# Second-layer weights in the first layer's place, aggregation in three PSUM banks, and the first second-layer tile moved ahead of the last query tile's turn

**Profile.** The page is one execution under the profiler, slowest core; times in us unless marked ns, Lnnn a source line. Parts: engine busy times, 40 slices in busy tenths (PEclk is TensorE's granted clock), DMA queues, the critical chain, the costliest instruction groups (busy, mean ns, idle before and its releaser), DMA issues.

```text
span 326.5 us, 6134 instructions
## 1 busy us (share of the span) xinstructions
PE 287.8 (88%) x2260; PEld 178.6 (55%) x2260; DVE 241.8 (74%) x484; ACT 164.2 (50%) x336; POOL 37.5 (11%) x42
## 2 busy tenths in 40 slices
PE   0499999899999999999999789999891889999990
PEld 0445545556556559455554445556551367777760
DVE  3999466788888869778878864458877437888881
ACT  3323356777644443467577754455333056566520
POOL 0002000000000000000000000000000333766432
PEclk9999999999999999999999999999997679999998
DMA  7841040121200002123224242216812242444410
GB/s 260 296 166 34 0 125 13 57 67 64 66 0 0 3 2 72 58 66 102 92 68 124 68 130 64 66 64 241 275 66 65 66 131 68 137 131 153 140 53 0
DMA packets 17309, 29.84 MB, mean 91 GB/s; under 512 B 3627, under 2 KB 8107, under 8 KB 17152
## 3 DMA queue, kind: packets, MB, share of 16 engines
q1 hardware_dynamic: 13232, 20.92, 19.8%
q0 software_dynamic: 2800, 7.30, 7.3%
q10 hardware_dynamic: 1248, 1.22, 1.2%
HBM read 24.25 MB, written 7.09 MB: 96 GB/s over the span
## 4 chain that ended last, share of the span: by engine, by line
PE 50%; DVE 30%; ACT 11%; issue 4%; DMA 3%; POOL 1%; ACTq 0%; DVEq 0%; POOLq 0%
PE ps L377 12%; PE ps L379 12%; PE ps L378 12%; ACT qf L812 5%; PE ps L511 4%; DVE zone L1000 4%; PE ps L430 3%; PE ps L658 2%; ACT zone L718 2%; DVE small L1146 2%; DVE small L1152 2%; DVE two L985 2%; DVE qf L1156 2%; DVE small L961 2%; DVE zone L1071 2%
## 5 line engine op out<-in xcount | busy, mean ns | idle before, releaser
L377 PE MATMUL ps<-zone 128*128 128x512 f16 (+2 forms) x168 | 62.7, 373 | 0.3 <-DVE two L995 0.3
L379 PE MATMUL ps<-zone 128*128 128x512 f16 (+2 forms) x168 | 62.6, 373 | 0.0
L378 PE MATMUL ps<-zone 128*128 128x512 f16 (+2 forms) x168 | 62.6, 373 | 0.0
L511 PE MATMUL ps<-one,two 128*128 128x420 f16 (+1 forms) x240 | 44.3, 340 | 2.6 <-ACT bc L828 2.6
L354 POOL DMA_INDIRECT two<-token_rows,small x17 | 17.2, 1015 | 240.0 <-DVE small L1391 229.6
L1000 DVE SCALAR_TENSOR_TENSOR zone<-stage,zone 128x1024 f16<-128x1024 f32 x26 | 31.7, 1220 | 6.8 <-ACT zone L718 6.7
L1071 DVE TENSOR_TENSOR zone<-csh,zone 128x1024 f16<-128x1024 f16 (+1 forms) x60 | 35.8, 646 | 0.0
L511 PEld LDWEIGHTS ps<-one,two 128*128 128x128 f16 x240 | 23.3, 98 | 22.4 <-ACT bc L828 3.1
L812 ACT ACTIVATE qf<-qf,small 128x64 f32<-128x64 f32 x80 | 20.2, 335 | 18.4 <-DVE small L1146 18.4
L718 ACT ACTIVATE zone<-stage 128x1024 f16<-128x1024 f32 x26 | 27.3, 1050 | 0.0
L379 PEld LDWEIGHTS ps<-zone 128*128 128x128 f16 x168 | 16.6, 99 | 18.5 <-issue 1.0
(11 more groups left out here) (189 smaller groups left out, 590.0 us busy)
## 6 DMA issues: line engine op xcount, KB each, us to landing
stage<-w SPq DMA_DIRECT2D x16, 512.0 KB, 3.8
token_rows<-X SPq DMA_DIRECT2D x5, 512.0 KB, 9.3
stage<-g SPq DMA_DIRECT2D x4, 512.0 KB, 4.7
one<-b2f SPq DMA_DIRECT2D x1, 2048.0 KB, 10.1
X<-x SPq DMA_DIRECT2D x1, 1024.0 KB
stage<-wk SPq DMA_DIRECT2D x2, 512.0 KB, 5.6
stage<-wv SPq DMA_DIRECT2D x2, 512.0 KB, 3.6
stage<-wq SPq DMA_DIRECT2D x2, 512.0 KB, 3.6
```

Of the source, the lines that this page charges most:

```text
L377: pe.matmul(o, lhs[0], rhs[0], start=start, stop=False)
L378: pe.matmul(o, lhs[0], rhs[1], start=False, stop=False)
L379: return pe.matmul(o, lhs[1], rhs[0], start=False, stop=stop)
L511: mm = pe.matmul(o, zz[:, a, s, m * P:(m + 1) * P], at[:, a, n0:n0 + n], start=(a == 0 and s == 0), stop=(a == T - 1 and s == 1))
```

**Starting point.**

| What | Value |
|---|---|
| time of the kernel, median of 3 runs | 327.78 us (327.44 to 328.6) |
| the profiled execution, its own time | 328.36 us |
| its span in the profile | 326.5 us |
| PE busy | 287.8 us (88%) |
| DVE busy | 241.8 us (74%) |
| ACT busy | 164.2 us (50%) |
| `agg` matmuls (line 511), 240 of them | 44.3 us, mean 340 ns, 2.6 us idle before them |
| mean granted TensorE clock | 0.975 |

**Computes.**

```python
xn = _layernorm(x)                                      # x: 1250 x 512
agg = jax.ops.segment_sum(xn[src], dst, num_segments=1250)   # 20000 edges
g = jax.nn.relu((xn + agg) @ W1 + b1) @ W2 + b2         # graph layer, 512 -> 512 -> 512
q, k, v = ...                                           # 8 heads of 64, from xn with Wq, Wk, Wv
q = softmax(q, axis=-1) * 64 ** (-0.5)
k = softmax(k, axis=-2)                                 # over the nodes
m = einsum('hnd,hde->hne', q, einsum('hnd,hne->hde', k, v))
x = x + g + m
xf = _layernorm(x)
e = argmax(xf @ Wg + bg); s = softmax(xf @ Wg + bg)[e]  # one of 8 experts per node
out = x + s * (relu(xf @ F1[e] + c1[e]) @ F2[e] + c2[e])    # 512 -> 256 -> 512
```

**Modification.** The second-layer weights (`wg2`) are stored where the first layer's (`wg1`) were, at the head of `zone`, instead of at its end, where they overlapped the transposed rows that the query product reads. The expert weights move up by one weight's width. The second-layer weights are loads 10 and 11 instead of 18 and 19, and the expert loads behind them come two later. `agg(i)` goes through three banks (7, 4, 2) instead of two (7, 4), and waits for the read of `agg(i - 3)` instead of `agg(i - 2)`. On PE the order at the end of the query stage was agg 6, turn 8, agg 7, turn 9, tile 0, agg 8, tile 1; it is agg 6, turn 8, tile 0, agg 7, turn 9, agg 8, tile 1. The order on DVE and ACT stays, but for which load each `w_part` treats.

```diff
@@ -119,8 +119,8 @@
         O_WQ = O_WV + W_W
         O_XT = O_WQ + W_W
         EX_W = NE * 2048
-        O_G2 = EX_W
-        assert O_G2 >= O_XT and O_G2 + W_W == O_XT + XT_W and GCH * KEYS <= 1024
+        O_G2, O_EX = O_G1, O_G1 + W_W
+        assert O_EX + EX_W == O_XT + XT_W and O_EX + 4 * 2048 <= O_WQ and GCH * KEYS <= 1024
         zone = sb("zone", [P, O_XT + XT_W])
         one = sb("one", [P, AT_W + E_W])
         two = sb("two", [P, 2 * XT_W])
@@ -141,8 +141,8 @@
         ohb = zone[:, O_OHB:O_OHK].bitcast(F16).rearrange("p (c n) -> p c n", c=2 * GCH)
         ohk = zone[:, O_OHK:O_OHK + GCH * KEYS].bitcast(F16).rearrange("p (c n) -> p c n", c=2 * GCH)
         xt = halves(zone, O_XT, XT_W, "p (k n) -> p k n", k=K4)
-        ffw = zone[:, 0:EX_W].bitcast(F16).rearrange("p (e s n) -> p e s n", e=NE, s=4)
-        ffh = zone[:, 0:EX_W].bitcast(F16).rearrange("p (e s n) -> p e s n", e=2 * NE, s=2)
+        ffw = zone[:, O_EX:O_EX + EX_W].bitcast(F16).rearrange("p (e s n) -> p e s n", e=NE, s=4)
+        ffh = zone[:, O_EX:O_EX + EX_W].bitcast(F16).rearrange("p (e s n) -> p e s n", e=2 * NE, s=2)
 
         def weight(start):
             return zone[:, start:start + W_W].bitcast(F16).rearrange("p (s k n) -> p s k n", s=2, k=K4)
@@ -192,6 +192,7 @@
 
         ps = ctx.enter_context(nc.psum_tensor("ps", [P, 8, 512], F32))
         TB, AB, PB = 0, 2, 4
+        AGG_BANKS = (PB + 3, PB, AB)
 
         stats, mv = sm2(T, 6), sm2(T, 2)
         vpe, sd, rstd, nwt = (sm(T) for _ in range(4))
@@ -288,12 +289,11 @@
                     (w2[e * HID:(e + 1) * HID, :].rearrange("(k p) n -> p k n", p=P),
                      ffh[:, 2 * e + 1, 0, :].rearrange("p (k n) -> p k n", k=2), ffh[:, 2 * e + 1, 1, :].rearrange("p (k n) -> p k n", k=2))]
 
-        for e in range(5):
-            LOADS += expert_loads(e)
+        LOADS += expert_loads(0)
         W_G1, W_K, W_V, W_Q, W_E0, W_G2 = 0, 2, 4, 6, 8, len(LOADS)
         LOADS += [(w_rows[4][:, 2 * h:2 * h + 2, :], wg2[:, 0, 2 * h:2 * h + 2, :], wg2[:, 1, 2 * h:2 * h + 2, :]) for h in range(2)]
-        W_E5 = len(LOADS)
-        for e in range(5, NE):
+        W_E2, W_E4 = W_G2 + 4, W_G2 + 8
+        for e in range(1, NE):
             LOADS += expert_loads(e)
         W_ALL = len(LOADS)
         AGG_AFTER = (3, 5, 6, 7, 8, 9)
@@ -502,10 +502,10 @@
 
             def agg(i):
                 m, n0, n = AGG[i]
-                pe.wait_ge(a_free, i - 1) if i >= 2 else pe.wait_ge(at_ok, T)
+                pe.wait_ge(a_free, i - 2) if i >= 3 else pe.wait_ge(at_ok, T)
                 if i == 1:
                     pe.wait_ge(ct_f, 2)
-                o = ps[:, PB + 3 if i % 2 == 0 else PB, 0:n]
+                o = ps[:, AGG_BANKS[i % 3], 0:n]
                 for a in range(T):
                     for s in range(2):
                         mm = pe.matmul(o, zz[:, a, s, m * P:(m + 1) * P], at[:, a, n0:n0 + n],
@@ -555,16 +555,9 @@
                     agg(a)
                     a += 1
                 turn_q(t - 2)
-            for t in range(T - 2, T):
-                agg(a)
-                a += 1
-                turn_q(t)
-            for a in range(a, 2 * K4):
-                agg(a)
-
             def rows_2(t):
                 if t < 2:
-                    pe.wait_ge(q_free, T)
+                    pe.wait_ge(q_free, T - 1 + t)
                     pe.wait_ge(pads_ok, 2)
                     pe.wait_ge(ct_lo, 1)
                     pe.wait_ge(w_lo, W_G2 + 2)
@@ -635,7 +628,13 @@
                 mm.then_inc(rank_done, 1)
 
             pe.wait_ge(wgc_ok, 3)
-            for t in range(T):
+            agg(a)
+            turn_q(T - 2)
+            rows_2(0)
+            agg(a + 1)
+            turn_q(T - 1)
+            agg(a + 2)
+            for t in range(1, T):
                 rows_2(t)
                 if t < K4:
                     agg(2 * K4 + t)
@@ -846,20 +845,20 @@
                     act.activation(at[:, :, bass.ds(WN * w, WN)], ps[:, AB, 0:KEYS].rearrange("p (d a) -> p a d", a=T),
                                    ACT.Copy).then_inc(gen_ev, 1)
 
-            w_part(W_E0 + 2)
-            i, a = W_E0 + 3, 0
+            w_part(W_G2)
+            i, a = W_G2 + 1, 0
             for t in range(2, T):
                 q_exps(t)
                 if t in AGG_AFTER:
                     a_relu(a)
                     a += 1
                 q_turned(t - 2)
-                if i < W_G2:
-                    if i == W_E0 + 6:
+                if i < W_E4:
+                    if i == W_E2:
                         act.wait_ge(ct_lo, 1)
                     w_part(i)
                     i += 1
-            assert i == W_G2
+            assert i == W_E4
             act.wait_ge(q_done, T)
             for t in range(T - 2, T):
                 w_part(i)
@@ -1236,7 +1235,7 @@
             q_second(1)
             for i in range(2):
                 dve.memset(rt[i][:, :, N:NPAD], 0.0).then_inc(pads_ok, 1)
-            i, a = W_E0 + 2, 0
+            i, a = W_G2, 0
             for t in range(2, T):
                 q_first(t)
                 w_part(i)
```

**Forecast.** PE's order was taken to set the time, all behind agg 8 shifting with it: 3.93 us of idle time plus some 0.15 us a wait gave 3.9 to 4.4 us; 4.1 us off made 323.7 us, range 322.6 to 325.4 us.

**Effect.** New time over old: 0.9856, so faster.

The changed kernel took 322.9 us (322.58 to 323.86) beside 327.61 us before (the three runs of the table above and a fourth): a ratio of 0.9856, interval 0.9826 to 0.9886, so 4.7 us less, with 3.7 to 5.7 us allowed by the interval. Its profiled execution took 322.58 us, with a span of 320.8 us.

What follows compares the result with a forecast made beforehand.

Steps and rivals of the forecast that it cites:

- recorded idle time: PE from agg 6 to tile 0: three waits of 0.61, 2.00 and 1.32 us, 3.93 us in all, would go.
- the pipeline running dry: On PE at each of the three waits: the matmul pipeline empties, costing an estimated 0.15 us each beyond the idle time.
- Each wait's reason: Ahead of agg 6 and agg 7, ACT's read of the aggregation two before; ahead of tile 0, DVE's low half of second-layer weights.
- ACT's order: Ahead of agg 7, 2.00 us: ACT reads agg 5 only at 184.00 us, standing behind the last tile's exponentials.
- The step that was off: End of the query stage: tile 0 (3.3 us) fills the last query tile's normalisation, which ends at 185.3 us; its turn doesn't wait.
- The way to a slower kernel: Routing into experts: PE's low clock lasts one slice longer and the wait returns in tile 1, about 329 us; slower 0.04.
- The other fear: Turn in tile 1's middle: needs tile 0's sum scaled by ACT, put near 192.7 us, 2 us before it is wanted.

**Why the prediction was right.**

**The main cause.** PE, the matmul engine, was idle three times (0.61, 2.00 and 1.32 us) between the sixth aggregation product (`agg(5)`) and the second layer's first tile (tile 0): twice for a bank that ACT had not read yet, once for the second-layer weights. The stretch sets the end. The changed kernel has none of the three, and the same work, from `agg(5)`'s start to `agg(8)`'s, takes 15.22 us instead of 19.65 us, 4.43 us less; the kernel's time fell by 4.7 us, from 327.61 to 322.9 us. All that follows hangs on that stretch and shifts with it: ACT's last aggregation read and the gather of the experts' rows both came 4.60 us earlier, which includes 0.17 us from ahead of the stretch.

**The size.** 3.93 us of recorded idle time and up to 0.5 us for the pipeline running dry were forecast, 4.1 us taken and 323.7 us given, in a range from 322.6 to 325.4 us. The stretch gave 3.93 and 0.50 us, so the term for the pipeline measured 0.17 us a wait where 0.15 us was estimated. The rest up to 4.7 us is within the ratio's interval (3.7 to 5.7 us). The 5.7 us between the two profiled spans include about 1 us from a low granted clock in the experts' first tiles, in the one execution before. Over the eight traces of the kernels compared here the work behind `agg(8)` took 132.8 to 133.4 us with such a stretch and 132.0 to 132.4 us without.

**Each wait's reason.** The third aggregation bank and the early weights were to take the waits away, and do. The weights' low half is over at 146.04 us in the changed kernel, instead of 189.76 us. With the early weights as the only change the wait ahead of tile 0 goes, and the time is 326.53 us beside 328.23 us. With two banks put back in the changed kernel a wait of 0.67 us ahead of the seventh product returns (324.08 us beside 328.23 us), but not the one of 2.00 us, which stood ahead of the eighth product, since tile 0 now stands ahead of that one. That long wait was put down to ACT's order, in which the read of `agg(5)` stood behind the last query tile's exponentials. ACT was itself idle ahead of these, for a sum of DVE's, as the trace before shows:

```profile
181.58 2.02 ACT L812 ACTIVATE qf<-qf,small 128x64 f32<-128x64 f32 x8 [1.73 <-DVE small L1146]
```

The product was over at 177.44 us and its two reads take 1.08 us, so reading it in that idle time is another remedy; no run tried it.

**The step that was off.** The prediction said that tile 0, moved ahead of the last query tile's turn, fills the time in which that tile is normalised. Once there are three banks no such time is left: with tile 0 put back behind the last turn, `agg(7)` runs to 185.60 us and the normalisation is over at 185.45 us. The only wait is 0.59 us, for the low half of an earlier query tile (which frees the turn's bank), and the stretch is 0.79 us longer. The move of tile 0 and the third bank are mostly two ways to remove the same wait: beside early weights the bank alone gives 2.17 us, the move alone 2.13 us, and both 2.96 us.

**What it didn't say.** It treated the three idle times as a sum, which is right only because all three reasons were removed together. The enabling part is the early weights. With the third bank as the only change nothing was won: the wait for the weights grew from 1.32 to 3.47 us, and the kernel took 330.31 us, slower than the 328.23 us before. With the third bank and the moved tile, but late weights, it took 333.94 us beside 328.11 us, with a wait of 8.22 us.

**The way to a slower kernel.** A lower granted clock for longer was named, one slice more than two in the routing, into the experts. The page of the kernel before shows three such slices, not two (7, 6, 7 in tenths); the third is at the experts' start, where the windows have 0.50 from 266 to 268 us. So what was feared was in the execution before, and the changed kernel's page has two slices (6, 7). The clock there made the changed kernel no slower. The danger was real nearer by: with the third bank as the only change the clock was at 0.56 to 0.59 of 2.4 GHz after the wait of 3.47 us, and tile 0 took 4.94 us instead of 3.26 us; with products put into that wait the clock stayed at 1.00 and tile 0 took 3.27 us. The changed kernel never idles in that stretch. The other fear was a wait of the turn in tile 1 for ACT's scaling, which was put 2 us ahead of need. There was none: the scaling was over at 192.61 us (191.89 and 0.72 us), 1.6 us ahead of the turn at 194.19 us.

**What to carry to other kernels.**

List the idle times of the engine that sets the end in the order of time, and ask of each what ends it: a wait that ends at a fixed time (here the weights, ready near 190 us by DVE's order in every run that had them late) swallows all that is gained ahead of it, so it has to go first. Two remedies for the same idle time, another buffer and other work put in the gap, give little more together than one of them alone (2.96 us beside 2.17 and 2.13 us). And work moved forward in an in-order queue is only worth as much as the readiness of its operands: beside three banks the same move took 0.79 us from the stretch with early weights and added 4.81 us to it with late ones.

**What the runs showed of the hardware.**

The granted clock went with how PE's idle time was spread. Before, PE was idle for 0.61, 2.00 and 1.32 us, with about 4 us of work between any two, and the clock stayed at 1.00. With the third bank as the only change about the same idle time, 4.07 us, was gathered in 0.60 and 3.47 us with one turn (0.63 us) between them, and the clock fell to half (1.2 GHz) for part of the 4 us behind it (0.59 and 0.56 in the two windows). With the third bank, the moved tile and late weights, in the wait of 8.22 us, it was at 1.00 in the window from 182 to 184 us, at 0.75 in the next and at 0.50 from 186 us on, and stayed there until 194 us, through the first 4 us of tile 0. Fourteen products whose result nobody reads, put into the wait of 3.47 us, kept it at 1.00. These are one trace each.

At the low clock 512-column products started 0.43 us apart, and 0.22 us at the full one. The Trainium skill, TensorE: Matmul & The Clock Gate, in Part 1 under "Wait — 56ns, not 53.3ns?", gives 426.7 ns and 215.7 ns for these products at 1.2 and 2.4 GHz, and the trace agrees.

In its wait for the late weights, PE started tile 0 0.37 us behind the end of DVE's instruction where it stood idle (third bank as the only change, 189.71 to 190.08 us), and 0.06 us behind it where the fourteen products stood ahead (189.63 to 189.69 us).
